# SyncE's two skewed loads of a half head, moved apart and each put behind a store

## The chip, the cores and the metric

The kernel runs on all 8 cores of one Trainium2 chip. Every core does an eighth of the batch (8 of 64 sequences) and the batch statistics of the whole. Its time is the device time in microseconds of the slowest core. The kernel before takes 321.13 us, the median of 3 runs (319.75 to 325.04). The engines are named TensorE (PE, its weight loads PEld), VectorE (DVE), ScalarE (ACT), GpSimd (POOL) and SyncE (SP). SyncE computes nothing: it issues DMAs, in the order of its program, and waits on semaphores between them.

## The reference

The input is x, 64 sequences of 256 steps with 128 channels, float32. The reference computes, in this order:

```python
y = conv1d(x, W, 5 taps) + b                   # 64 x 252 x 128
h = relu(batch_norm(y) * gamma + beta)         # mean and variance over all 64 sequences
n = layernorm(h)
q, k, v = n @ Wq + bq, n @ Wk + bk, n @ Wv + bv   # 8 heads of 16 channels
p = pos_emb @ Wp + bp                          # 511 relative positions
bd = rel_shift((q + pos_bias_v) @ p.T)[..., :T] * scale
scores = ((q + pos_bias_u) @ k.T) * scale + bd
h = h + softmax(scores) @ v @ Wo + bo
h = h + ffn(layernorm(h))                      # for this width the layer gives back its input
```

What matters here is `bd`, the relative-position part of the scores. `rel_shift` moves row t of the product by t columns. For every head and sequence that is a 252 x 252 table, in which each row starts one element further on.

## The kernel before, in words

The first stage (until about 124 us in the profile) computes the convolution and its statistics, the second (until about 147 us) the normalised input and the projections. The third, `attend_block`, is the one that the change touches.

**The skew.** TensorE multiplies queries and positions in groups of 16 time steps by 8 sequences (`raw`, line 1119): 128 partitions x 272 columns, unshifted. ScalarE (`copy_raw`, line 1255; VectorE for some early ones, line 1321) copies each group from PSUM to `raw_sb`. Four groups make a chunk. SyncE's `store_raw(c)` (line 1033) writes a chunk, 544 KB, to `scratch_scores` in HBM with a row pitch of 288 elements. `load_bd(half, part)` (line 1045) reads it back into `bd` with a pitch that is one element less for each time step, and so does the shift: 128 partitions (times) x 4 sequences x 252, 504 KB. Part 0 holds sequences 0 to 3, part 1 holds 4 to 7.

**The halves.** A half is half of the queries (128 times) of one head; there are 16 (`HALVES`), taken two heads at a time (`half_of`). A half has 8 groups, thus 2 chunks (`CHUNKS`, so named in the code: 2 chunks a half, 32 in all), and 4 steps (`HALF_STEPS`) of attention, 64 steps in all (N). A step handles two sequences of one half: TensorE's scores (line 1153), VectorE's `add_positions` (line 1337), which adds `bd` and takes the maximum, ScalarE's exponentials (line 1269), GpSimd's scaling (line 1099), TensorE's turn of the weights (line 1182) and their product with the values (line 1199), VectorE's copies (lines 985, 1354, 1356). Steps 4h and 4h+1 need part 0 of half h; steps 4h+2 and 4h+3 need part 1.

**Which step makes which chunk.** Chunks 0 to 5 are made ahead of the steps. After that each step makes two more groups (`raw_groups`), so chunk c (from 6 on) comes out of steps 2(c - 6) and 2(c - 6) + 1; ScalarE copies its groups just ahead of those steps' exponentials. In step pairs the store of chunk 2h+2 can go at steps 4h-8 and 4h-7, that of 2h+3 at 4h-6 and 4h-5, that of 2h+4 at 4h-4 and 4h-3. In three pairs of heads some steps also make the keys of the next pair (`key_tile`, lines 1137 and 1262).

**Buffers and waits.** `raw_sb` has 6 slots (`RAW_SLOTS`): a copy into a slot waits for the store of six chunks before. `bd` has 4 buffers (`BUFFERS`): a load waits for VectorE's additions of four halves before. Each load also waits (line 1040) for the landing of both stores of its half, 2h and 2h+1.

**The order of SyncE** is written out by hand in the loop over c. Before: store c; if c is the first chunk of a half (`late == 0`), both loads of the half before it; else, for some halves, `load_queries` (line 126): three loads of 128 KB each that bring a later head's queries into `q_stack`. For half h, then: store 2h+2, load h part 0, load h part 1, store 2h+3, store 2h+4, load h+1 part 0, and so on.

Of the kernel before, what the change touches and what calls it, by code (L numbers as in the profile page):

```python
# [28 lines left out]
def wait(engine, semaphore, value):  # L29

    if value > 0:
        engine.wait_ge(semaphore, value)


def dram(ap, offset, pattern):
    return bass.AP(tensor=ap.tensor, offset=offset, ap=pattern)
# [82 lines left out]
def load_stack(sp, s, stack, parts, which, slots, head, loaded, only=None):  # L119

    pair, side = divmod(head, 2)
    place = pair % stack.shape[1]
    for slot, part in enumerate(slots):
        row = STACK * side + slot
        if only in (None, part):
            sp.dma_start(stack[row:STACK * (side + 1):STEP, place, :, :].rearrange("p x y -> p (x y)").bitcast(F32),
                         parts[head:PARTS:s.H, which, part, :].bitcast(F32)).then_inc(loaded[place][side], 16)
# [717 lines left out]
def attend_block(nc, s, movers, ident, eps, wv_sb, bv_rows, wo_sb, bo_rows, xn_t, parts, v_sb, p_stack, q_stack, k_stack, q_loaded,  # L845
# [4 lines left out]
    HALVES = 2 * s.H  # L850
# [3 lines left out]
    CHUNKS = HALF // s.CHUNK  # L854
# [17 lines left out]
    with ExitStack() as ctx:  # L872
# [67 lines left out]
        def half_of(m):  # L940
            pair, rest = divmod(m, 4)
            return 2 * pair + rest % 2, rest // 2
# [12 lines left out]
        def store_output(engine, f):  # L955
            a, batches = quarter(f)
            for first, end in OUT_ROWS[a]:
                engine.dma_start(dram(out, (batches.start * s.T + a * s.TT + first) * s.D,
                                      [[s.D, end - first], [s.T * s.D, 4], [1, s.D]]),
                                 h_tiles[first:end, a, batches, :])\  # L960
                  .then_inc(out_stored, 16)
# [9 lines left out]
        def wait_copied(engine, groups):  # L971
            wait(engine, raw_by_act, groups - by_dve(groups))
            wait(engine, raw_by_dve, by_dve(groups))
# [52 lines left out]
        @block.sync  # L1026
        def _(sp):
            def store_raw(c):
                wait_copied(sp, s.CHUNK * (c + 1))
                half, i = divmod(c, CHUNKS)  # L1030
                head, a = half_of(half)
                i += CHUNKS * a
                sp.dma_start(dram(scratch, head * scratch.shape[1] + s.CHUNK * i * s.group_step(),
                                  [[s.PITCH, s.WROWS], [s.group_step(), s.CHUNK], [1, s.STORED]]),
                             raw_sb[:, c % RAW_SLOTS, :, :]).then_inc(raw_stored[c % RAW_SLOTS], 16)

            def load_bd(half, part):
                head, a = half_of(half)
                for c in range(CHUNKS * half, CHUNKS * (half + 1)):
                    sp.wait_ge(raw_stored[c % RAW_SLOTS], 16 * (c // RAW_SLOTS + 1))  # L1040

                wait(sp, s_summed, 2 * HALF_STEPS * (half - 3))
                query = s.B * s.PITCH - 1
                first, end = s.B // 2 * part, s.B // 2 * (part + 1)
                sp.dma_start(bd[:, half % BUFFERS, first:end, :],  # L1045
                             dram(scratch, head * scratch.shape[1] + s.TT * a * query + s.WIN - 1 + first * s.PITCH,
                                  [[query, s.TT], [s.PITCH, s.B // 2], [1, s.T]]))\
                  .then_inc(bd_loaded[half % BUFFERS][part], 16)

            def load_queries(head):  # L1050
                wait(sp, raw_ready, 2 * s.GROUPS * (head // 2 - Q_SLOTS + 1))
                wait(sp, q_turned, s.PAIRS * (head // 2 - Q_SLOTS + 1))
                load_stack(sp, s, q_stack, parts, QUERIES, QUERY_SLOTS, head, q_loaded)


            for c in range(CHUNKS * HALVES):
                store_raw(c)
                half, late = divmod(c, CHUNKS)
                if half >= 1 and late == 0:
                    load_bd(half - 1, 0)  # L1060
                    load_bd(half - 1, 1)
                elif half >= 1:
                    pair, rest = divmod(half, 4)
                    if pair and rest in (1, 2) and 2 * pair + rest + 1 < s.H:
                        load_queries(2 * pair + rest + 1)
            load_bd(HALVES - 1, 0)
            load_bd(HALVES - 1, 1)
            for f, done, count in ((0, out_by_dve, 4), (1, out_by_act, 4), (LAST, out_by_dve, 8)):
                sp.wait_ge(done, count)
                store_output(sp, f)  # L1070
            sp.wait_ge(out_stored, 16 * 2 * (len(OUT_ROWS[0]) + len(OUT_ROWS[1])))
# [34 lines left out]
        def _(pe):  # L1106
# [80 lines left out]
            def values(n):  # L1187

                head, _, batches = step(n)
                wait_weights(pe, n)  # L1190
                wait(pe, o_copied, n // 2 - 1)
                if n == 0:
                    pe.wait_ge(v_copied, 4 * s.PAIRS)
                cols = slice(s.DK * (head % 2), s.DK * (head % 2 + 2))
                place = s.TT * (n % 2)
                for j in range(2):
                    for i, b in enumerate(batches):
                        c = s.TP * j + s.TT * i
                        last = nc.tensor.matmul(o_p[value_rows(i + 2 * (n // 2 % 2)), place:place + s.TT], v_sb[:, b, j, head // 2, cols],  # L1199
                                                e_t[:, n % 2, c:c + s.TT], start=(j == 0), stop=(j == 1))  # L1200
                last.then_inc(o_ready, 1)
# [309 lines left out]
```

## Time and profile before

| | |
|---|---|
| median of the runs | 321.13 us (3 runs, 319.75 to 325.04) |
| the profiled execution | 320.81 us; its slowest core, core 4, has a span of 319.0 us |
| spans of the 8 cores | 312.0 to 319.0 us |
| mean granted TensorE clock of core 4 | 0.926 |
| PE, DVE, ACT, POOL busy | 88%, 73%, 52%, 33% of the span |
| additions of the positions (line 1337) | first at 162.8 us, last at 302.3 us |
| stores of raw scores | 32 of 544 KB |
| skewed loads | 32 of 504 KB |
| query loads into `q_stack` | 18 of 128 KB |

How to read it: the profile is of one execution, on its slowest core. Busy time is the union of an engine's instructions. Waits are told as idle time of an engine before an instruction, with what released it. A DMA's time runs from its issue to its landing, its time in the queue behind others included. All the DMAs named here are issued by SyncE and go through one queue (q1).

### The profile page before, as it was taken

The page shows a single profiled execution, that of the slowest core. Times are in us where ns is not written, and L with a number is a line of the kernel's source. Part 1 is how long each engine was busy: PE and PEld are TensorE (multiplying, and loading weights), DVE is VectorE, ACT ScalarE, POOL GpSimd, SP SyncE. Part 2 cuts the span into 40 slices and gives each one's busy share as a digit, 9 for nine tenths or more (in the row PEclk, how much of TensorE's full clock was granted, in tenths as well). Part 3 has the DMA queues.
Part 4 walks back from the last instruction along what each step waited for, and adds up shares of the span by engine and source line. Part 5 has one row for each costly group of instructions (what it writes and reads, how often), then busy time and mean ns, then how long its engine had stood idle before and what let it go on. Part 6 is the DMA issues. An engine that isn't in the chain of part 4 may idle for free.

```text
span 319.0 us, 5676 instructions; the slowest of 8 cores (312.0 to 319.0 us)
## 1 busy us (share of the span) xinstructions
PE 282.1 (88%) x1762; PEld 205.9 (65%) x1762; DVE 232.6 (73%) x643; ACT 167.4 (52%) x476; POOL 106.8 (33%) x129
## 2 busy tenths in 40 slices
PE   3999999999999996696969999898999889977980
PEld 2778788888888885445746665555666556644750
DVE  3679999999650033966574778867897899898985
ACT  2543440330200023694577768777787888754772
POOL 8200000040000003312824755349454875553520
PEclk9999999999999998588995979799599999999996
DMA  7973942510000000006789777999898989877104
GB/s 171 313 213 107 285 156 70 224 50 5 1 1 2 0 0 1 2 0 164 180 238 262 207 197 198 286 295 276 264 253 249 312 221 281 251 228 226 44 18 114
DMA packets 40949, 50.75 MB, mean 159 GB/s; under 512 B 2904, under 2 KB 38584, under 8 KB 39992
## 3 DMA queue, kind: packets, MB, share of 16 engines
q1 hardware_dynamic: 40396, 50.14, 54.3%
q10 hardware_dynamic: 524, 0.25, 0.3%
q8 instruction: 15, 0.25, 0.3%
q14 instruction: 14, 0.11, 0.1%
HBM read 28.35 MB, written 18.86 MB: 148 GB/s over the span
## 4 chain that ended last, share of the span: by engine, by line
DMA 25%; DVE 9%; PE 8%; ACT 6%; issue 4%; SPq 1%; DVEq 0%; ACTq 0%
DMA scratch_scores<-raw_sb 18%; DMA bd<-scratch_scores 7%; ACT e_sb L1269 3%; PE e_p L1182 2%; DVE x_neg L1337 2%; DVE e_t L985 2%; DVE y L1356 2%; PE o_p L1199 2%; ACT raw_sb L1255 1%; SPq L1045 1%; PE s_p L1153 1%; DVE y L1354 1%; PE o_p L1169 1%; PE raw_p L1137 1%; PE raw_p L1220 1%
## 5 line engine op out<-in xcount | busy, mean ns | idle before, releaser
L1099 POOL TENSOR_TENSOR e_sb<-e_sb,inverse 128x504 f32<-128x504 f32 x64 | 65.7, 1027 | 68.8 <-DVE inverse L1326 66.0
L1269 ACT ACTIVATE e_sb<-x_neg,neg_max 128x252 f32<-128x252 f32 x128 | 63.5, 499 | 32.9 <-DVE neg_max L1337 29.5
L348 PE MATMUL gram_p<-x_parts 128*128 128x512 f32 (+1 forms) x312 | 77.7, 357 | 0.0
L348 PEld LDWEIGHTS gram_p<-x_parts 128*128 128x128 f32 x312 | 58.4, 188 | 10.6 <-issue 1.3
L1337 DVE CUSTOM_DVE_ANT_0 x_neg<-s_p,bd 128x252 f32<-128x252 f32 x128 | 48.2, 414 | 19.9 <-DMA bd<-scratch_scores 15.4
L1182 PE MATMUL e_p<-ident,e_sb 128*128 128x128 f32 x256 | 44.9, 302 | 6.0 <-DVE e_t L985 4.6
L1119 PE MATMUL raw_p<-p_stack,q_stack 64*128 64x272 f32 x114 | 37.0, 381 | 9.0 <-ACT raw_sb L1255 5.8
L1199 PE MATMUL o_p<-e_t,v_sb 128*32 128x128 f32 x512 | 42.5, 290 | 0.2 <-ACT e_t L985 0.2
L1182 PEld LDWEIGHTS e_p<-ident,e_sb 128*128 128x128 f32 x256 | 30.7, 152 | 17.6 <-issue 7.5
L351 PE MATMUL gram_p<-x_parts 128*128 128x512 f32 x104 | 41.1, 395 | 0.0
L985 DVE COPY e_t<-e_p 128x512 f32<-128x512 f32 x56 | 38.2, 682 | 3.6 <-PE o_p L1199 1.5
L1255 ACT ACTIVATE raw_sb<-raw_p 128x272 f32<-128x272 f32 x110 | 36.7, 384 | 7.1 <-PE raw_p L1119 7.1
L1153 PE MATMUL s_p<-k_stack,q_rows 64*128 64x256 f32 x128 | 34.9, 350 | 2.2 <-DVE raw_sb L1321 1.2
L450 ACT ACTIVATE x_parts<-x_raw 128x3072 fp32r<-128x3072 f32 (+2 forms) x7 | 16.4, 2339 | 37.2 <-PE gram_p L351 22.6
L1199 PEld LDWEIGHTS o_p<-e_t,v_sb 128*32 128x32 f32 x512 | 24.2, 113 | 12.4 <-issue 10.4
L1153 PEld LDWEIGHTS s_p<-k_stack,q_rows 64*128 64x128 f32 x128 | 20.6, 198 | 16.6 <-issue 9.2
L1119 PEld LDWEIGHTS raw_p<-p_stack,q_stack 64*128 64x128 f32 x114 | 20.1, 200 | 15.8 <-ACT raw_sb L1255 10.7
L510 DVE TENSOR_REDUCE sums<-x_raw 128x128 f32<-128x2560 f32 (+2 forms) x7 | 26.9, 3848 | 0.1
L1269 ACT ACTIVATION_READ_ACCUMULATOR e_sb<-x_neg,neg_max 128x1 f32 x128 | 24.3, 190 | 0.0
L517 DVE TENSOR_TENSOR x_parts<-x_raw,x_parts 128x3072 fp32r<-128x3072 f32 (+2 forms) x7 | 19.7, 2818 | 5.1 <-ACT x_parts L450 5.1
L1084 POOL CAST q_rows<-q_stack 128x512 fp32r<-128x512 f32 x16 | 18.0, 1139 | 13.0 <-DMA q_stack<-parts 12.8
L351 PEld LDWEIGHTS gram_p<-x_parts 128*128 128x128 f32 x104 | 19.5, 187 | 4.4
(178 smaller groups left out, 346.2 us busy)
## 6 DMA issues: line engine op xcount, KB each, us to landing
scratch_scores<-raw_sb SPq DMA_DIRECT2D x32, 544.0 KB, 8.2
bd<-scratch_scores SPq DMA_DIRECT2D x32, 504.0 KB, 5.9
x_raw<-in_x_chunks SPq DMA_DIRECT2D x4, 1536.0 KB, 7.1
q_stack<-parts SPq DMA_DIRECT2D x18, 128.0 KB, 6.6
x_raw<-in_x_chunks SPq DMA_DIRECT2D x2, 768.0 KB, 8.3
x_raw<-in_x_chunks SPq DMA_DIRECT2D x1, 1280.0 KB, 13.7
x_in<-in_x_own SPq DMA_DIRECT2D x4, 256.0 KB, 7.4
p_stack<-pos_parts SPq DMA_DIRECT2D x24, 32.0 KB, 1.8
```

The source lines that it names most:

```text
L348: nc.tensor.matmul(gram_p[bank][:, 0:2 * lags * s.D], high, data[:, t + lag:t + lag + lags, :, :].rearrange("p t a c -> p (t a c)"), start ...
L351: last = nc.tensor.matmul(gram_p[3][:, :], low, data[:, t + 1:t + s.CONTEXT, HIGH, :], start=first, stop=False)
L510: nc.vector.tensor_reduce(to, x_raw[:, i % RAW_PLACES, 0:SIZES[i], :].rearrange("p t c -> p c t"), AX_X, ALU.add)\
L985: op(e_t[:, n % 2, :], e_p[n % 2][:, :]).then_inc(done, 1)
L1099: nc.gpsimd.tensor_tensor(data, data, inverse[:, n % E_SLOTS, :].unsqueeze(2).to_broadcast([s.TT, 2, s.T]), ALU.mult).then_inc(normed, 1)
L1119: nc.tensor.matmul(bank((RAW, q))[0:s.WROWS, 0:s.STORED], queries, p_stack[rows, pair, window:window + s.STORED], start=True, stop=True)\
L1153: last = nc.tensor.matmul(s_p[n % 2][0:s.TT, s.TP * i:s.TP * (i + 1)], q_rows[rows, pair % Q_ROWS, b, s.TT * a:s.TT * (a + 1)], k_stack[ro ...
L1182: last = nc.tensor.matmul(e_p[n % 2][:, c:c + s.TT], e_sb[:, n % E_SLOTS, i, PARTS * j:PARTS * (j + 1)], ident[0:s.TT, 0:s.TT], start=True ...
L1199: last = nc.tensor.matmul(o_p[value_rows(i + 2 * (n // 2 % 2)), place:place + s.TT], v_sb[:, b, j, head // 2, cols], e_t[:, n % 2, c:c + s ...
L1255: nc.scalar.activation(raw_sb[:, c % RAW_SLOTS, q % s.CHUNK, :], bank((RAW, q))[0:s.WROWS, 0:s.STORED], ACT.Copy)\
L1269: nc.scalar.activation(e_sb[:, n % E_SLOTS, a, 0:s.T], x_neg[:, n % 2, a, :], ACT.Exp, scale=-1.0, bias=neg_max[:, n % 2, a:a + 1], accum_ ...
L1337: nc.vector.tensor_tensor_reduce(x_neg[:, n % 2, i, :], s_p[n % 2][0:s.TT, s.TP * i:s.TP * i + s.T], bd[:, half % BUFFERS, b, :], scale=-1 ...
```

## The change

In the loop over c the two loads of a half no longer stand together. For half 0 nothing changes. From half 1 on, part 0 stands behind store 2h+3 (the second chunk of the next half), and part 1 behind store 2h+4 (the first chunk of the half after that). The order is then: store 2h+3, load h part 0, store 2h+4, load h part 1, store 2h+5, load h+1 part 0. After the last store come part 1 of half 14 and both parts of half 15. `load_queries` stays behind the same stores, now with a load ahead of it. No wait, no size and no buffer is changed.

```diff
--- before.py
+++ after.py
@@ -1056,13 +1056,18 @@
             for c in range(CHUNKS * HALVES):
                 store_raw(c)
                 half, late = divmod(c, CHUNKS)
-                if half >= 1 and late == 0:
-                    load_bd(half - 1, 0)
-                    load_bd(half - 1, 1)
-                elif half >= 1:
+                if c == CHUNKS:
+                    load_bd(0, 0)
+                    load_bd(0, 1)
+                elif late == 0 and half > CHUNKS:
+                    load_bd(half - 2, 1)
+                elif late and half >= 1:
+                    if half > 1:
+                        load_bd(half - 1, 0)
                     pair, rest = divmod(half, 4)
                     if pair and rest in (1, 2) and 2 * pair + rest + 1 < s.H:
                         load_queries(2 * pair + rest + 1)
+            load_bd(HALVES - 2, 1)
             load_bd(HALVES - 1, 0)
             load_bd(HALVES - 1, 1)
             for f, done, count in ((0, out_by_dve, 4), (1, out_by_act, 4), (LAST, out_by_dve, 8)):
```

## Rows read from the trace of the kernel before

**Rows 1.** The page: DMA tenths in 40 slices, and the chain that ended last, by line.
```profile
DMA  7973942510000000006789777999898989877104
...
DMA scratch_scores<-raw_sb 18%; DMA bd<-scratch_scores 7%; ACT e_sb L1269 3%; PE e_p L1182 2%; DVE x_neg L1337 2%; DVE e_t L985 2%; DVE y L1356 2%; PE o_p L1199 2%; ACT raw_sb L1255 1%; SPq L1045 1%; PE s_p L1153 1%; DVE y L1354 1%; PE o_p L1169 1%; PE raw_p L1137 1%; PE raw_p L1220 1%
```

**Rows 2.** The chain in order of time, 195 to 220 us: start us, us, what.
```profile
195.32 9.19 DMA scratch_scores<-raw_sb
204.56 0.36 SPq L1045
...
205.57 8.37 DMA scratch_scores<-raw_sb
213.99 5.57 DMA bd<-scratch_scores
...
219.72 0.32 DVE x_neg L1337
```

**Rows 3.** Timeline of SyncE, 175 to 195 us: start us, us, line, operation, count.
```profile
175.19 0.91 SPq L1045 DMA_DIRECT2D bd<-scratch_scores  x2
176.20 1.80 SPq L1033 DMA_DIRECT2D scratch_scores<-raw_sb  x2
184.71 0.91 SPq L1045 DMA_DIRECT2D bd<-scratch_scores  x2
185.71 1.98 SPq L1033 DMA_DIRECT2D scratch_scores<-raw_sb  x2
194.32 0.91 SPq L1045 DMA_DIRECT2D bd<-scratch_scores  x2
```

**Rows 4.** Waits of the core: who <- whom, us in total, times, longest.
```profile
DVE x_neg L1337 <- DMA bd<-scratch_scores: 15.4, 9, 2.2
```

**Rows 5.** A window per half: PE, PEld, DVE, ACT, POOL busy, clock, DMA share, GB/s.
```profile
172.00:181.00 9.00, 9.00 (x67) 6.12 (x68) 6.53 (x26) 7.58 (x26) 6.67 (x7) 0.76 0.81 223
...
245.00:254.00 9.00, 7.57 (x66) 4.86 (x64) 7.43 (x28) 7.13 (x26) 5.51 (x6) 1.00 1.01 310
...
sum 124.00, PE 111.69 PEld 72.77 DVE 102.41 ACT 91.28 POOL 69.77; mean PE 7.98 PEld 5.20 DVE 7.32 ACT 6.52 POOL 4.98
```

**Rows 6.** Short windows by transfer, same columns: loads, gap, loads, stores, gap, loads, loads.
```profile
157.00:161.00 4.00, 4.00 (x24) 2.95 (x22) 4.00 (x13) 0.87 (x3) 1.27 (x1) 1.00 0.68 111
...
176.00:177.00 1.00, 1.00 (x12) 0.68 (x10) 0.53 (x5) 0.68 (x3) 0.85 (x2) 0.85 0.18 10
177.00:181.00 4.00, 4.00 (x41) 2.77 (x38) 2.86 (x9) 3.51 (x13) 3.15 (x4) 1.00 0.80 176
182.50:184.50 2.00, 1.06 (x6) 0.67 (x7) 1.92 (x7) 1.40 (x6) 1.84 (x2) 1.00 1.09 364
186.00:187.00 1.00, 0.96 (x5) 0.77 (x5) 0.99 (x5) 1.00 (x4) 0.69 (x2) 0.77 0.38 26
224.50:228.00 3.50, 3.50 (x20) 2.45 (x20) 3.40 (x12) 2.88 (x12) 1.91 (x2) 0.50 0.97 256
...
292.50:296.00 3.50, 3.07 (x29) 1.96 (x28) 3.39 (x16) 2.46 (x8) 1.74 (x3) 1.00 0.97 294
```

**Rows 7.** Issues (KB each, median us to landing), and the skewed load's own landings.
```profile
scratch_scores<-raw_sb SPq DMA_DIRECT2D x32, 544.0 KB, 8.2
bd<-scratch_scores SPq DMA_DIRECT2D x32, 504.0 KB, 5.9
...
q_stack<-parts SPq DMA_DIRECT2D x18, 128.0 KB, 6.6
...
DMA to landing us min/median/max: 3.8/5.9/8.7
```

**Rows 8.** Timelines: ScalarE's last copies of chunk 9; VectorE at steps 8 and 12.
```profile
177.61 0.66 ACT L1255 ACTIVATE raw_sb<-raw_p 128x272 f32<-128x272 f32 x2
...
181.73 0.42 DVE L1337 CUSTOM_DVE_ANT_0 x_neg<-s_p,bd 128x252 f32<-128x252 f32 x1 [1.64 <-DMA bd<-scratch_scores]
...
191.17 0.42 DVE L1337 CUSTOM_DVE_ANT_0 x_neg<-s_p,bd 128x252 f32<-128x252 f32 x1 [2.02 <-PE s_p L1153]
```


## The prediction

> **What bounds the kernel now.** Half of the page is a statistics stage that the change leaves alone; from about 163 us on, 64 steps of attention run, 16 halves of 4 steps. I read the chain that ended last first: DMA holds a quarter of the span, and 18% is the store of raw scores, 7% the skewed load; the DMA digits stand at 7 to 9 through this stage [rows 1]. Taken in order of time, it is the same piece again and again: a store of 7 to 9 us, SyncE's issues, another store, a load of 5.6 us, then VectorE's addition of the positions [rows 2]. SyncE's own timeline shows why [rows 3]: it issues the two loads of a half in one go, then two stores, and then nothing for about 7 us, because the next load's wait (line 1040) is for the first of those two stores. At 176.20 the two stores go out; the next loads go at 184.71, the next at 194.32. The queue moves only when a store that was put behind two loads has landed. So a half costs 9.5 us here, and VectorE finds the scores late: 9 waits, 15.4 us [rows 4].
>
> The compute engines would be faster. In 14 halves from 172 to 296 us, 8.86 us each, VectorE is busy 102.41 us, 7.32 a half; TensorE 7.98 (its busy time holds pipelined time); ScalarE 6.52 [rows 5]. So the pace without late scores lies between 7.3 and 8.0 us; I take 7.7, and 8.86 - 7.7 = 1.16 us a half is all that a perfect order could give: 16 us in 14 halves.
>
> Is the DMA itself the bound? Here lies the doubt. The stores run at 364 GB/s [rows 6]: 544 KB (0.557 MB) takes 1.53 us. The loads don't: 111 and 176 GB/s in two early stretches, 256 in a later one, 294 at the end, where no store runs beside or after them [rows 6]. For 504 KB (0.516 MB) that is 2.93 us at 176, 2.02 at 256, 1.76 at 294. Two gaps of a microsecond, at 176 and 186 us, where loads start, move 10 and 26 GB/s.
>
> **The change, part by part.**
>
> Taken away: SyncE's stall on a fresh store. The first load of half h stood behind store 2h+2 and waited for store 2h+1, just issued; it now stands behind store 2h+3, with a store and a load between it and the one it waits for. A store is issued once per two steps, so the awaited store is 7.7 to 8.9 us old (two chunks); in a queue that holds one load and one store ahead its landing takes about 2.35 + 1.53 + 2.0 = 5.9 us, 2.0 being the least landing of a load, 3.8, less its 1.76 us of data [rows 7]. The wait is then met on arrival. Stores 9 and 10 show what this frees: ScalarE ended the copies of chunk 9 at 178.27 and SyncE issued its store at 185.71 [rows 3, 8].
>
> Moved: no instruction is added or removed. 32 stores, 32 loads, 18 query loads, all still on SyncE's one queue; each issue costs it 0.4 to 0.6 us, as before, hidden under the waits for copies. The query loads (128 KB each, three per head, 6.6 us to landing) stay behind the first load of a half; the heads they serve begin a half or more later, and nothing in the waits of VectorE names them, so I cost their place at nothing; their data, 0.39 MB in each of 6 halves, is (0.39 / 364 GB/s) 1.1 us a time, 0.46 us when spread over 14 halves.
>
> The price in lead time: the first load of a half is issued one chunk later, the second two. Chunk 9 was copied at 178.27; the load now behind its store is wanted by step 12, which began at 191.17 [rows 8]. Between lie two waits of VectorE, 1.64 and 2.02 us, that would be gone, so 9.2 us are left. (The second has TensorE as its releaser, but the loads issued at 184.71 land about then: 5.9 us at the median [rows 7].) The store takes 1.5, the load 2.35, the fixed part 2.0: 5.9. With another load still ahead it is 8.2. The margin is 1 to 3 us: enough, not ample. What would be late next is the same load.
>
> The new pace: with the stall gone the DMA queue never runs dry, and a half costs what its packets cost, unless compute costs more. Two stores 3.06; query loads 0.46; two loads at the price of a load behind a store, which the trace shows only in part (before, the second load always stood behind the first). Its ends: 1.76 us (294 GB/s, rows 6) and, if each load passes through the slowest stretch shown, 0.516 MB at 111 GB/s = 4.6 us. I take 2.35: five of the 14 halves resemble the early rows (2.93), nine the later one (2.02). That gives 3.06 + 0.46 + 4.70 = 8.22 us, above compute's 7.7, below today's 8.86. Gain 0.64 x 14 = 9.0 us. At the start the loads of half 1 now stand behind one and two more stores while nothing waits on a landing yet: 1.5 us lost. At the end the last four loads come in one go with no store after them: at nothing, since their steps have slack. Sum: 7.5 us less than 320.81, the profiled execution's own time (span 319.0, 1.8 us around it), which stands 0.3 us under the median of the three runs. Forecast 313.3 us.
>
> The load rate is where a page can be weighed. By the rows, loads crawl at 111 to 256 GB/s while stores reach 364. The Trainium skill (HBM Reference, Specifications) gives each core of a pair an effective 358 GB/s from the memory they share. By that figure a half's four transfers would need 6.0 us, under compute's pace, and the time would be that of rival 3 below; the trace agrees for the stores alone.
>
> **The rivals.**
>
> 1. The queue was no stall but a full pipe. Between the landing of one store and the next loads' data the pipe idles under 1 us [rows 6], and the load pair, the two stores and what surrounds them fill the rest: at 2.93 us a load in every half, 3.06 + 0.46 + 5.86 = 9.4, no better than today. Blend of both: 8.5 to 8.9. For it: the DMA digits. Against: in 245 to 254 us, with query loads in the queue as well, it moved 310 GB/s, where the first of these windows shows 223 [rows 5], so the pipe has room. The time: 316 to 323, 319 in the middle.
>
> 2. The slower side: each load pays the slow start by itself. Today one change from stores to loads per half, afterwards two. Its place is the first packets of a load behind a store (4 us at 176 GB/s at 177 us). It decides from a load of (8.86 - 3.06 - 0.46) / 2 = 2.67 us upwards; at 3.4 us, between 2.93 and 4.6 and nearer the first, a half is 10.3 us, 14 x 1.46 = 20 more: 341. Even 3.0 gives 9.5 and 330. The load that stands later is then late at every half. For it: the slow stretches sit right behind the stores. Against: at the last half, one store then a pause, the rate is 294. The Trainium skill (HBM Reference, Latency) has an average access of 0.2 us grow to 2 under high load; the crawl behind the stores looks like it, and two changes per half would meet it twice.
>
> 3. Compute becomes the bound. If loads and stores that alternate run as the last pair does, 1.76 us a load, the pipe needs 3.06 + 0.46 + 3.52 = 7.04, under compute; the pace is then about 7.7, with the key copies that ScalarE has in some halves. Gain 14 x 1.16 = 16, less 1.5 at the start: 306.
>
> 4. The change doesn't free the queue: the load still blocks because the awaited store lands later than two chunks. Stores land in 8.2 us at the median [rows 7], and two chunks are 7.7 to 8.9, so it is thinkable; the time stays, 319 to 322. It ends where rival 1 does.
>
> **How the numbers follow.** Forecast 0.41 (308 to 315), rivals 1 and 4 together 0.30, rival 2 0.20, rival 3 0.09. 313.3 is the likeliest case's. Its own range, with a load at 2.1 to 2.55 us, is 307 to 317. The range that should hold the time in 8 of 10 reaches down into rival 3 (305) and up over rivals 1 and 4 to the near part of rival 2: 305 to 329. A change under 2% (314.7 to 327.5 against 321.1) is about what a measurement cannot tell from none. Faster by over 2%: most of the forecast case, 0.37, and rival 3, 0.09, make 0.46. Within: the rest of the forecast, rivals 1 and 4, and a little of rival 2, 0.36. Slower: 0.18 of rival 2.
>
> **What would show it.** Right: SyncE's timeline alternates one store, one load; the store-landing waits vanish from its waits, and it waits for ScalarE's copies; store 9 goes out within a microsecond of its copies; the pause from one half to the next falls to about 8.2 us; the chain shows loads or VectorE, no longer a store of 7 to 9 us; the rate in the stretch rises above 255 GB/s. Rival 2: waits of VectorE for the loads at the second step pair of a half as well as the first, more than 15.4 us in all, and load landings above 7 us with rates under 200 behind each store. Rival 3: hardly a wait for a load, VectorE busy over 90%. Rival 4: SyncE still waits for landings. The prediction falls if a load behind a store takes more than 2.67 us of the pipe, or if TensorE's granted clock, 0.76 in the first of the 14 windows and 1.00 in a later one [rows 5], comes out otherwise.

## The result, and the profile after

| | before | changed |
|---|---|---|
| median of the runs | 321.12 us (319.75 to 325.04, 4 runs) | 308.42 us (305.84 to 327.91, 4 runs) |
| ratio to the kernel before | 1 | 0.9584, 95% interval 0.9508 to 0.9661 |
| spans of the 8 cores, profiled execution | 312.0 to 319.0 us | 300.8 to 305.5 us |

The kernel is 4.2% faster; 313.3 us (305 to 329) was forecast. The run at 327.91 us fell in a disturbed state that any 8-core kernel shows now and then, and the ratios, here and below, leave such runs out, while the medians and ranges in microseconds hold all runs. The profile below is of core 1, the slowest; in its code each line behind the loop over c is 5 higher than before (the additions are now L1342).

SyncE's timeline, where the change sits (start us, us, line, operation, count; it answers to [rows 3]), and ScalarE's last copies of chunk 9:

```profile
180.44 0.36 SPq L1033 DMA_DIRECT2D scratch_scores<-raw_sb  x1
180.90 0.46 SPq L1045 DMA_DIRECT2D bd<-scratch_scores  x1
184.55 0.36 SPq L1033 DMA_DIRECT2D scratch_scores<-raw_sb  x1
185.00 0.46 SPq L1045 DMA_DIRECT2D bd<-scratch_scores  x1
188.26 0.36 SPq L1033 DMA_DIRECT2D scratch_scores<-raw_sb  x1
188.72 0.45 SPq L1045 DMA_DIRECT2D bd<-scratch_scores  x1
...
179.76 0.66 ACT L1260 ACTIVATE raw_sb<-raw_p 128x272 f32<-128x272 f32 x2
```

Here it is one store, one load, every 3.7 to 4.1 us. The copies of chunk 9 end at 180.42 and its store is issued at 180.44; before, 7.4 us passed between the two [rows 3, 8].

The waits (who <- whom, us in total, times, longest), SyncE's and VectorE's, of after; VectorE's answers to [rows 4]:

```profile
SPq L1033 <- ACT raw_sb L1260: 63.0, 25, 4.1
...
SPq L32 <- DMA scratch_scores<-raw_sb: 4.1, 1, 4.1
...
SPq L1040 <- DMA scratch_scores<-raw_sb: 1.0, 2, 0.7
...
DVE x_neg L1342 <- DMA bd<-scratch_scores: 3.7, 3, 1.6
```

and SyncE's of before:

```profile
SPq L32 <- DMA scratch_scores<-raw_sb: 58.9, 11, 7.1
...
SPq L1040 <- DMA scratch_scores<-raw_sb: 19.0, 4, 6.7
SPq L1033 <- ACT raw_sb L1255: 10.7, 17, 1.7
```

SyncE waited 78 us for landings of stores and 11 us for copies; now it waits 5 us for landings and 63 us for copies. It keeps pace with the compute engines instead of with its own stores. VectorE's waits for loads shrank from 15.4 us to 3.7.

The chain that ended last, by engine (page, part 4; it answers to [rows 1]):

```profile
DVE 23%; PE 13%; issue 5%; ACT 4%; DMA 3%; POOL 2%; DVEq 0%; SPq 0%; ACTq 0%
```

and the same line of before:

```profile
DMA 25%; DVE 9%; PE 8%; ACT 6%; issue 4%; SPq 1%; DVEq 0%; ACTq 0%
```

DMA was 25% of the chain and is 3%, and VectorE leads. The additions of the positions in after (min/median/max ns, start of the first and the last):

```profile
L1342 DVE CUSTOM_DVE_ANT_0 x_neg<-s_p,bd x128: 385/415/423, 165.3 to 288.5; 128x252 f32<-128x252 f32 x128
```

One window over the 14 halves 1 to 14 of each kernel (PE, PEld, DVE, ACT, POOL busy, clock, DMA share, GB/s), after and then before:

```profile
173.60:281.50 107.90, 103.66 (x892) 68.89 (x892) 100.84 (x390) 90.01 (x326) 69.03 (x67) 0.98 0.99 283
```

```profile
172.10:295.50 123.40, 111.09 (x890) 72.37 (x892) 101.90 (x390) 90.78 (x326) 69.38 (x67) 0.93 0.87 253
```

The same 390 VectorE instructions take the same busy time, 100.84 against 101.90 us, in a window 15.5 us shorter: 7.71 us a half instead of 8.81. VectorE is busy in 93% of it. That is the whole gain and a little more: the span is 13.5 us shorter, because on this core the first addition came at 165.3 us, not at 162.8; on other cores of either kernel it lies between 162 and 167, so that is no effect of the change. Before is shown here on core 4, which was its slowest. Over all eight cores the pace (from the first addition of step 4 to that of step 56, divided by 13 halves) was 8.5 to 9.0 us, 8.65 on average, and is 7.6 to 7.8, 7.68 on average.

The landings tell the same from the other side (issue to landing, medians; [rows 7] before):

```profile
scratch_scores<-raw_sb SPq DMA_DIRECT2D x32, 544.0 KB, 6.1
bd<-scratch_scores SPq DMA_DIRECT2D x32, 504.0 KB, 7.3
```

A store, behind one load and not two, lands in 6.1 us instead of 8.2. A load, behind a store, takes 7.3 instead of 5.9, and yet is late less often, since it is no longer issued late.

### The profile page after: what moved, and what is told of

The parts are those of the page before. It is cut to its first block, busy times and chain, and to the rows that moved or that the text cites. A ratio compares the mean times of both kernels' runs of the same rounds, so it can differ in the third digit from the quotient of the medians.

```text
span 305.5 us, 5676 instructions; the slowest of 8 cores (300.8 to 305.5 us)
## 1 busy us (share of the span) xinstructions
PE 277.0 (91%) x1762; PEld 204.2 (67%) x1762; DVE 231.1 (76%) x643; ACT 167.0 (55%) x476; POOL 106.3 (35%) x129
## 4 chain that ended last, share of the span: by engine, by line
DVE 23%; PE 13%; issue 5%; ACT 4%; DMA 3%; POOL 2%; DVEq 0%; SPq 0%; ACTq 0%
DVE e_t L985 7%; DVE x_neg L1342 5%; DMA bd<-scratch_scores 3%; PE e_p L1187 3%; DVE y L1361 3%; DVE y L1359 2%; ACT e_sb L1274 2%; PE o_p L1204 2%; PE raw_p L1142 2%; PE s_p L1158 2%; PE o_p L1174 2%; POOL e_sb L1104 2%; DVE neg_max L1342 1%; DVE q_stack L1411 1%; DVE inverse L1331 1%
## 5 line engine op out<-in xcount | busy, mean ns | idle before, releaser
L348 PEld LDWEIGHTS gram_p<-x_parts 128*128 128x128 f32 x312 | 58.4, 188 | 10.6 <-issue 1.3
L1342 DVE CUSTOM_DVE_ANT_0 x_neg<-s_p,bd 128x252 f32<-128x252 f32 x128 | 48.2, 414 | 6.1 <-DMA bd<-scratch_scores 3.7
L1187 PE MATMUL e_p<-ident,e_sb 128*128 128x128 f32 x256 | 42.4, 290 | 2.4 <-POOL e_sb L1104 1.3
L1204 PE MATMUL o_p<-e_t,v_sb 128*32 128x128 f32 x512 | 40.7, 281 | 0.2 <-ACT e_t L985 0.2
L1124 PE MATMUL raw_p<-p_stack,q_stack 64*128 64x272 f32 x114 | 35.6, 371 | 5.2 <-PEq L657 2.3
L1187 PEld LDWEIGHTS e_p<-ident,e_sb 128*128 128x128 f32 x256 | 28.8, 145 | 13.4 <-issue 4.4
L1158 PE MATMUL s_p<-k_stack,q_rows 64*128 64x256 f32 x128 | 33.7, 340 | 1.2 <-DVE raw_sb L1326 1.2
L1204 PEld LDWEIGHTS o_p<-e_t,v_sb 128*32 128x32 f32 x512 | 23.4, 110 | 11.3 <-issue 10.2
L1158 PEld LDWEIGHTS s_p<-k_stack,q_rows 64*128 64x128 f32 x128 | 19.8, 191 | 14.5 <-issue 11.0
L315 POOL MEMSET q_stack<- 128x4096 f32 x1 | 3.5, 3528 | 57.3 <-DVE x_parts L517 57.3
```

The lines of the kernel that those rows point to most:

```text
L348: nc.tensor.matmul(gram_p[bank][:, 0:2 * lags * s.D], high, data[:, t + lag:t + lag + lags, :, :].rearrange("p t a c -> p (t a c)"), start ...
L1124: nc.tensor.matmul(bank((RAW, q))[0:s.WROWS, 0:s.STORED], queries, p_stack[rows, pair, window:window + s.STORED], start=True, stop=True)\
L1158: last = nc.tensor.matmul(s_p[n % 2][0:s.TT, s.TP * i:s.TP * (i + 1)], q_rows[rows, pair % Q_ROWS, b, s.TT * a:s.TT * (a + 1)], k_stack[ro ...
L1187: last = nc.tensor.matmul(e_p[n % 2][:, c:c + s.TT], e_sb[:, n % E_SLOTS, i, PARTS * j:PARTS * (j + 1)], ident[0:s.TT, 0:s.TT], start=True ...
L1342: nc.vector.tensor_tensor_reduce(x_neg[:, n % 2, i, :], s_p[n % 2][0:s.TT, s.TP * i:s.TP * i + s.T], bd[:, half % BUFFERS, b, :], scale=-1 ...
```

## The experiments

All on 8 cores; ratios are to the kernel before on the same chip. The theory to test (A): what cost time was one wait in SyncE's order, for a store that had just been put behind two loads. Its rivals: the gain comes from stores and loads that alternate (B); it comes from the later place of the loads as such; and the changed kernel's pace is still set by the DMA queue (D), not by compute (C).

**Together again, but a chunk later.**

```diff
                 if c == CHUNKS:
                     load_bd(0, 0)
                     load_bd(0, 1)
-                elif late == 0 and half > CHUNKS:
-                    load_bd(half - 2, 1)
                 elif late and half >= 1:
                     if half > 1:
                         load_bd(half - 1, 0)
+                        load_bd(half - 1, 1)
...
-            load_bd(HALVES - 2, 1)
```

> Both loads of a half stand together again, as before the change, but one chunk later, behind store 2h+3 instead of 2h+2; nothing alternates. Theory A (what was paid for was SyncE's stall on a store that had only just been issued; the store waited for here is two chunks old): 306 to 312 us, as the changed kernel (308.4), the store-landing waits of SyncE gone. Theory B (the gain comes from stores and loads that alternate in the queue, so that slow loads hide beside stores): most of the gain is lost, 316 to 321.

Measured: 313.35 us, ratio 0.967 (0.958 to 0.976). The median lies between the two statements, so the kernel was run again beside the changed one in more rounds.

> The changed kernel in more rounds, beside the next two on one chip: ratio to before 0.955 to 0.961 (twice 0.958 so far).

Measured for the changed kernel: 308.61 us, 0.9584 (0.9535 to 0.9633).

> Both loads together behind store 2h+3, in more rounds: it had 0.967 against 0.958 on another chip. If standing apart is worth something of its own beside the later place, the ratio stays 0.5% to 1.2% above the changed kernel's; if only the fresh store mattered, the two are equal within 0.3%.

Measured for the pair: 311.45 us, 0.9566 (0.9502 to 0.9631). By the ratio that is 0.2% below the changed kernel, where it had been 0.9% above: no difference that these ratios can tell. On core 1 (span 303.8 us) SyncE waits mostly for copies, as in the changed kernel:

```profile
SPq L1033 <- ACT raw_sb L1258: 49.3, 24, 3.5
...
SPq L1040 <- DMA scratch_scores<-raw_sb: 6.0, 3, 4.4
SPq L32 <- DMA scratch_scores<-raw_sb: 5.7, 3, 4.3
```

Most of the gain is there without standing apart, so B falls as the main cause. One thing stays open. The pair's runs scatter more (306.91 to 316.99 us, against 306.79 to 310.42 for the changed kernel beside them), and in the one that was profiled, the longest, VectorE waited 5.4 us a core for loads, averaged over the eight, against 2.5 in the changed kernel's. Whether the pair itself makes loads late in some runs is not shown.

**Apart, but hardly later.** Part 0 keeps its old place behind store 2h+2; part 1 goes behind store 2h+3.

```diff
-                elif late == 0 and half > CHUNKS:
-                    load_bd(half - 2, 1)
+                elif half > 1 and late == 0:
+                    load_bd(half - 1, 0)
                 elif late and half >= 1:
                     if half > 1:
-                        load_bd(half - 1, 0)
+                        load_bd(half - 1, 1)
...
-            load_bd(HALVES - 2, 1)
```

> The loads stand apart but nearly as early as before: part 0 behind store 2h+2 (where both stood), part 1 behind store 2h+3. Part 0 still waits for store 2h+1, one chunk old. Theory A: that store now has one load ahead of it, not two, and lands after about 1.3 + 2.35 + 1.5 + 0.6 = 5.8 us; with 1 us of issues the cycle is 7 us, under compute's 7.5 to 7.7 a half, so 307 to 313 us, with some SyncE waits for landings left (1 to 3 us a half) that delay no store. If the wait for a fresh store costs its full length whatever stands around it: 316 to 321.

Measured: 313.97 us, ratio 0.971 (0.963 to 0.979): some 70% of the gain (50 to 90% by the interval). SyncE's and VectorE's waits on core 1 (span 305.6 us):

```profile
SPq L32 <- DMA scratch_scores<-raw_sb: 44.9, 12, 5.2
...
SPq L1040 <- DMA scratch_scores<-raw_sb: 11.8, 3, 5.0
...
DVE x_neg L1341 <- DMA bd<-scratch_scores: 0.9, 2, 0.5
```

Here are the most instructive lines of the case. SyncE still waits 57 us for landings, more than I expected, and this core runs at the pace of the changed kernel, 7.70 us a half, with hardly a late load; so does core 0, with 58 us of such waits, 7.62 us and no late load. The length of a wait in the queue is not its cost. Before, it closed a loop that was longer than a half's compute; here the awaited store has one load ahead of it instead of two, and the loop is shorter. The later place as such is not needed for most of the gain. The missing 30% can be seen on the other six cores of the same profile (of the longest of the four runs, 316.87 us): loads come late by 2.8 to 6.7 us in all, and a half takes 7.9 to 8.3 us. Why they come late there is argued only: 7 us of loop (the expectation's estimate) under 7.7 us of compute leave little when a store lands late.

**The order of before, without the fresh wait.** Each load reads the half before its own, so the scores of the wrong half are added; bytes, order and places are those of before.

```diff
-                head, a = half_of(half)
-                for c in range(CHUNKS * half, CHUNKS * (half + 1)):
+                head, a = half_of(max(half - 1, 0))
+                for c in range(CHUNKS * max(half - 1, 0), CHUNKS * (max(half - 1, 0) + 1)):
```

> The order of before, both loads behind store 2h+2, but each load reads the scores of the half before its own (so the scores of the wrong half are added) and waits for that half's stores, which landed long ago; the same bytes move. Theory A: 305 to 311 us. Theory B: still 316 to 321, since nothing alternates.

Measured: 306.84 us, ratio 0.9513 (0.9457 to 0.9569). This is the clean one: the two loads stand together, at their old place, and all of the gain is there, by taking away the wait alone; the pace over the eight cores is 7.5 to 7.8 us a half. Its stores and loads take over 10 us to land (KB each, median us from issue to landing):

```profile
scratch_scores<-raw_sb SPq DMA_DIRECT2D x32, 544.0 KB, 10.6
bd<-scratch_scores SPq DMA_DIRECT2D x32, 504.0 KB, 10.5
```

A is shown. B is refuted as the cause of the gain, and so is the later place as such: 10.5 us from issue to landing cost nothing that the time shows, as long as SyncE goes on issuing. The kernel even stands a little below the changed one (0.951 against 0.958), and its loads, which have one to two chunks more of lead, are late by 1.6 us a core on average, against 3.0.

**No later loads.** The changed kernel with the loads of halves 0 to 3 alone; VectorE's additions of the later halves wait for nothing new and add what the buffers hold.

```diff
             def load_bd(half, part):
+                if half >= BUFFERS:
+                    return
...
-                    dve.wait_ge(bd_loaded[half % BUFFERS][n % HALF_STEPS // 2], 16 * (half // BUFFERS + 1))
+                    dve.wait_ge(bd_loaded[half % BUFFERS][n % HALF_STEPS // 2], 16)
```

> The changed kernel with the skewed loads of the first four halves alone; the other 12 halves add what the four buffers hold (24 of 32 loads and 12 MB of DMA left out). Theory C (the changed kernel is bound by its compute engines, 7.5 us a half, rival 3 of the prediction): 303 to 307 us, only the late loads around 170 and 200 us gained. Theory D (the DMA queue still sets the pace): under 301.

Measured: 305.91 us, ratio 0.9502 (0.9455 to 0.9549). With 24 of 32 loads gone, the pace from 180 to 260 us (core 6) is still that of the compute engines:

```profile
180.00:260.00 80.00, 77.55 (x704) 51.87 (x704) 76.68 (x295) 71.71 (x262) 54.16 (x53) 0.98 0.60 187
```

DMA share 0.60, VectorE busy 96%, TensorE 97%. C holds for the stretch of steady work: without those loads a half takes 7.4 to 7.6 us over the eight cores (7.52 on average), with them 7.6 to 7.8. The changed kernel is within 0.9% of this kernel's 0.950. That is not yet the floor of the compute, since this kernel keeps the late first load of half 1 (step 4, core 6, the slowest):

```profile
174.10 0.42 DVE L1344 CUSTOM_DVE_ANT_0 x_neg<-s_p,bd 128x252 f32<-128x252 f32 x1 [4.24 <-DMA bd<-scratch_scores]
```

**What the pipe can carry.** The changed kernel with every second chunk, then with every chunk (`return 2`), written a second time, to a spare tensor. Whoever waits for a chunk's store, the loads and the copies into its slot, waits for both writings.

```diff
+        def copies(c):
+            return 1 + c % 2
...
                              raw_sb[:, c % RAW_SLOTS, :, :]).then_inc(raw_stored[c % RAW_SLOTS], 16)
+                if copies(c) == 2:
+                    sp.dma_start(dram(spare, ...), raw_sb[:, c % RAW_SLOTS, :, :]).then_inc(raw_stored[c % RAW_SLOTS], 16)
```

> The changed kernel with one store more per half: every second chunk is also written to a spare tensor (16 stores of 544 KB more; the load waits for them too). It asks what a load costs in a queue that is full. If compute is the bound (7.6 us a half) and the pipe below it, the pipe is now 3 x 1.53 + 0.46 + 2 L a half. At the L of the prediction, 2.35: 9.75, so 308 + 2.1 x 14 = 338 us. If a load between stores costs what the last pair of before cost, 1.76: 8.57, so 322 us. If the pipe has still more room: under 315.

> The same with every chunk stored twice (32 stores more), 4 x 1.53 + 0.46 + 2 L a half. At L = 2.35: 11.3 us a half, 360 us. At 1.76: 10.1, 343 us. The difference to the kernel with one more store per half gives the price of a store in a full queue, 1.5 us a half or some 20 us in all, and with it L.

Measured: 338.37 us (1.043, three runs) and 364.03 us (1.130, two runs). The first number is the one written down for a load of 2.35 us, but the profiles don't bear that price out: it came by luck. Core 4 of each, window 180 to 280 us (columns as before), one extra store a half and then two:

```profile
180.00:280.00 100.00, 92.23 (x723) 60.27 (x722) 80.73 (x306) 75.89 (x272) 56.62 (x56) 0.91 1.08 314
```

```profile
180.00:280.00 100.00, 82.02 (x565) 53.09 (x565) 64.18 (x244) 61.99 (x219) 45.71 (x45) 0.81 1.09 313
```

VectorE's waits for the loads in the same two:

```profile
DVE x_neg L1350 <- DMA bd<-scratch_scores: 20.5, 13, 6.3
```

```profile
DVE x_neg L1350 <- DMA bd<-scratch_scores: 53.1, 25, 8.6
```

The full queue of this core moved 314 GB/s with three stores to two loads and 313 with four; over all eight cores it was 303 to 318 and 312 to 316. If both kinds move at that common rate, a load (0.516 MB) costs 1.65 us and a store (0.557 MB) 1.78: an estimate, with which the step from one extra store to two agrees, 1.9 us a half on this core. The loop issues four groups of query loads, 0.39 MB each, or 0.11 MB a half on average over 14 halves. So the pipe needs, for the kernel as changed, (2 x 0.557 + 2 x 0.516 + 0.11) / 313.5 GB/s = 7.2 us a half; with one store more 9.0, with two 10.8. The measured pace on that core was 9.1 and 11.0 us.

Where the time of the first kernel went can be read on core 1, the slowest of its profile (336.6 us) and of the changed kernel's (305.5 us). Its first addition comes at the same time in both. Of the 31.1 us between them, 5.5 lie between that addition and step 4, 21.9 between steps 4 and 56 (9.44 against 7.76 us a half), and 3.8 behind step 56. The first piece is the first load of half 1:

```profile
179.11 0.42 DVE L1350 CUSTOM_DVE_ANT_0 x_neg<-s_p,bd 128x252 f32<-128x252 f32 x1 [6.67 <-DMA bd<-scratch_scores]
```

So 338 us is made of about 9 us a half on average over the cores (9.14), where the sum for 2.35 us had 9.75, plus a late start, a late end and the slowest core's own pace, which that sum did not have. The core's mean granted TensorE clock was 0.89, where the changed kernel had 0.94; what share of the slower pace is the clock's is open.

**Query loads one by one.** In the profile after, the longest wait for a load (1.58 us) is for one that stands behind a group of three query loads:

```profile
196.53 2.35 SPq L126 DMA_DIRECT2D q_stack<-parts  x3
199.06 0.44 SPq L1033 DMA_DIRECT2D scratch_scores<-raw_sb  x1
199.61 0.67 SPq L1045 DMA_DIRECT2D bd<-scratch_scores  x1
...
210.43 0.42 DVE L1342 CUSTOM_DVE_ANT_0 x_neg<-s_p,bd 128x252 f32<-128x252 f32 x1 [1.58 <-DMA bd<-scratch_scores]
```

```diff
-                    pair, rest = divmod(half, 4)
-                    if pair and rest in (1, 2) and 2 * pair + rest + 1 < s.H:
-                        load_queries(2 * pair + rest + 1)
+                first = c - 4 * CHUNKS - 1
+                pair, i = divmod(first, 4 * CHUNKS)
+                if first >= 0 and pair < 2 and i < 6:
+                    load_query_part(2 * (pair + 2) + i // 3, i % 3)
```

(`load_query_part` is `load_queries` for one of its three DMAs, with the same two waits; its definition is left out here. The groups stood behind chunks 11, 13, 19 and 21; the single loads stand behind chunks 9 to 14 and 17 to 22, so some also go out earlier.)

> The changed kernel with the 12 later query loads issued one per chunk (behind chunks 9 to 14 and 17 to 22) instead of three in a row behind four chunks. In the profile of the changed kernel the longest wait for a load (1.6 us) stands behind such a group of three. If the late loads left there come from the groups: 1 to 3 us faster than the changed kernel, 305 to 308. If not: the same within 1 us.

> The changed kernel itself, on the chip of these runs, to set the others beside it: ratio to the kernel before 0.95 to 0.965, as measured first (0.958).

Measured: 306.35 us, 0.9506 (0.9432 to 0.9579), beside the changed kernel's 308.51 us, 0.9582 (0.950 to 0.9665). In more rounds:

> The changed kernel with the query loads one per chunk, in more rounds: 0.5% to 1% below the changed kernel, at the ratio of the kernel without the later loads (0.950), if it has reached the pace of the compute engines.

Measured: 305.41 us, 0.9484 (0.9438 to 0.9529), against the changed kernel's 0.9584 (0.9535 to 0.9633) on the same chip. The intervals don't touch. This version beats both kernels, by 5.2% and by 1.0%, and stands where the kernel without the later loads stood. The profiles show the same: at steps 18 to 22 and 34 to 40, those of the loads around the groups, the eight cores of the changed kernel have 14 late loads, those of this version none in one profile and one in the other. What stays late is the first load of half 1 (core 2 of the last run, the slowest):

```profile
173.57 0.42 DVE L1351 CUSTOM_DVE_ANT_0 x_neg<-s_p,bd 128x252 f32<-128x252 f32 x1 [3.49 <-DMA bd<-scratch_scores]
```

The groups do harm only where the lead is small: the kernel without the fresh wait keeps them, has its loads a chunk or two earlier, and shows three late loads at those steps.

## Why the prediction was right or wrong

**The stall** was read rightly, and it was the whole of it. The store of chunk 9 goes out on its copies, of SyncE's 78 us of waits for landings 5 are left, and taking away this one wait, with order and bytes as before, gives 0.951.

**The price of the transfers** was the step that failed. I took 1.53 us for a store and 2.35 for a load, from windows in which stores or loads ran alone: 364 GB/s and 176 to 256 [rows 6]. In a queue that never runs dry they cost 1.78 and 1.65, as estimated from the kernels with extra stores. The pipe needs 7.2 us a half and not 8.22, so it lies under compute's pace, and the case that came is rival 3, to which I gave 0.09 and 306 us. The forecast kept the DMA queue as the bound and so had a little over half the gain (0.64 us a half where 1.1 came). That 308.4 us lies within the 307 to 317 given for the forecast's own case is luck: the range was wide, and the mechanism behind it did not come. What I had not asked was whether a load's slow start is the load's own or belongs to a queue that has just been emptied; the windows of before with query loads, at 310 GB/s [rows 5], already spoke for the second, and I named them only against rival 1. Why the loads were slow in those windows, no run tells.

**The pace of compute** was taken at 7.7 us a half and met at 7.71, but part of that is late loads: without the later loads a half took 7.4 to 7.6 us. So 7.7 was a little high, and a little luck is in that agreement too.

**Two slips in the working.** The query loads were counted in six halves of the window; two of the six groups go out ahead of the steps (six loads at 142.9 us in the profile before), so the term is 0.31 us a half at its own rate, not 0.46. And between the first load of a half and the store that it waits for stand two stores and two loads, not one of each. Neither would have changed the forecast's case.

**The rate of the memory.** The Trainium skill (HBM Reference, Specifications) has about 358 GB/s for each core of a pair. By that the pipe takes 6.0 us without the query loads and compute is the bound, which is what happened. The full queues here moved 303 to 318 GB/s, 11 to 15% under that figure: for this mixture the verdict that follows from it held, the rate wasn't reached.

**The lead time.** The margin of 1 to 3 us was enough for most loads. They land in 7.3 us at the median, 10.7 at most; on core 1 three are late, 3.7 us in all: the first of half 1, and two that stand behind query loads. Those I had costed at nothing for their place: they cost about 1% (the spread version), so that step was mis-sized too. The bytes are the same in the spread version, so it was their standing in groups of three at those places that delayed a load.

**The start** was put at 1.5 us lost. On core 1 VectorE waits 1.1 us for the first load of half 1 and adds at 173.6 us; on core 4 of before it waited 2.0 us and added at 172.1. From the first addition to that of step 4 the eight cores took 7.3 to 9.3 us before (7.9 on average) and 7.6 to 10.6 after (8.8): 0.8 us more on average, 3 on the cores hit most. The direction was right and the size about so; no run singled it out.

**Rival 1** (a pipe that is full already) had the DMA share of 0.87 and the sum of prices for it; the pipe was kept busy with slow transfers, and a busy share is not a rate. **Rival 2** (each load pays its own slow start) did not come: VectorE's waits for loads fell to 3.7 us, and the price of 1.65 us a load is far from the decisive 2.67. Whether the crawl behind the stores is a latency that grows under load, as that rival supposed, no run shows. **Rival 4** (the wait stays because two chunks are too short) did not come either: 5 us of landing waits are left of 78. The sign that I named for rival 3, "VectorE busy over 90%", is what the window shows, 93%. The last sign, TensorE's granted clock, did come out otherwise: 0.98 over the 14 halves, where before had 0.93; by how much that helped is open.

## What to carry to other kernels

A queue that waits, between issues, for one of its own transfers makes a loop: the time from that issue to its landing plus everything put ahead of it. Compare the length of that loop with the compute of one turn; if it is longer, put the awaited transfer one turn further back, and don't count the waits themselves, which on two cores lasted 57 and 58 us in all and cost nothing. Leave room, too: with the loop only just under the compute, the other six cores had late loads. And price a transfer by the rate of the queue when it is full, found by adding transfers until the kernel slows, not by windows in which the queue had just run dry.

## What the runs showed of the hardware that I had not expected

- A kind of transfer had no fixed rate here. Windows of loads showed 111 to 294 GB/s, a window of stores 364 [rows 6]; mixed and queued deep, three stores to two loads moved 303 to 318 GB/s and four to two 312 to 316, over the eight cores.
- The landing time in a deep queue grew to 10.5 us (from 5.9 for a load before) in a kernel that was among the fastest (0.951).
- TensorE's granted clock goes with the waits: 0.98 over the 14 halves of the changed kernel, 0.93 before, 0.91 and 0.81 on core 4 where the pipe was overfilled. These are means of two levels; single windows show 1.00 (2.4 GHz) and 0.50 (1.2 GHz) [rows 6]. That late loads cost a second time through the clock is argued, not shown: no run separates that share.
